# Decoder layer on eight cores: cross-attention in eight phases of four heads instead of four phases of eight

## The chip, the cores and the metric

The kernel runs on the 8 cores of one Trainium2 chip. Each core works on one element of the batch with all the weights, and the cores exchange nothing. A time is the device time of one execution, in microseconds (us), of its slowest core. The kernel before takes 280.89 us (median of 3 runs, 280.29 to 281.66).

A core has five engines, each with a queue of its own that it works off in order: TensorE (PE, matrix products into PSUM; PEld is its loading of stationary operands), VectorE (DVE), ScalarE (ACT), GpSimd (POOL) and SyncE (SP), which here issues every DMA.

## The reference

One decoder layer, pre-norm, on x of 8 x 256 x 256, every product of numbers in float32:

```python
x = x + self_attention(layernorm(x))        # 16 heads of 128, 4 key heads, sliding window of 64
x = x + cross_attention(layernorm(x), ctx)  # 16 heads of 16; ctx: 1601 keys
x = x + moe(layernorm(x))                   # 8 experts, the best 2 of each row

def attention(q, k, v):                     # inside cross_attention
    scores = jnp.einsum('bqhd,bkhd->bhqk', q, k) * scale
    probs = jax.nn.softmax(scores, axis=-1)
    return jnp.einsum('bhqk,bkhd->bqhd', probs, v)
q = rms_norm(linear(x, q_w, q_b), norm_q_w)
k = rms_norm(linear(ctx_txt, k_w, k_b), norm_k_w)            # text keys
k_img = rms_norm(linear(ctx_img, k_img_w, k_img_b), norm_k_img_w)
out = attention(q, k, v) + attention(q, k_img, v_img)        # 1344 text keys, 257 image keys
return linear(out, o_w, o_b)
```

So each query row has two softmaxes for each head, with a maximum of its own over the text keys and another over the image keys.

## The kernel before

One list, `SCHEDULE`, written out by `schedule()` (L170), sets the order of everything. Every entry is a tuple such as `("st", 5)`, and each engine goes through the same list and issues its part of an entry. `bank_uses()` (L252) gives each product's result one of the eight PSUM banks by turn, and semaphores per bank carry "full" and "read". What an engine waits for therefore holds up all that stands behind it in its own queue.

**Before the cross-attention steps.** Self-attention, and beside it the projection of the 1601 context keys (`ct`, `kv`, `kt`). Keys and queries are split into three bfloat16 parts; 112 rows (`KROWS`) of seven products of parts give a score in float32 quality. The split keys go to the tiles `ks01_made` (heads of groups 0 and 1; four heads are a group) and `ks23_wq` (groups 2 and 3) by 28 DMAs, seven for each group (`kd`, L530). The queries come in two tiles of 128 rows. A tile's chain is: product with `wo` (`o`, in four parts), layer norm (`x1`, `xa`), transpose (`xT`), query projection (`q`, `qsq`), split (`qr`), and for each group four products with the identity (`qx`, L706) that put the parts into `QS`.

**Maxima.** Before a group's softmax, the maximum of every query's scores is computed by products of `QS` with three chunks of 448 text keys and one of 257 image keys per head (`mx`, L718), each followed by a reduction on VectorE (L1113). Heads listed in `COPIED` (L116) go another way: ScalarE copies the three text chunks to bfloat16 (L918) and one VectorE instruction (`hm`, L1117) takes the maximum of all 1344. `mred` (L1123 to L1125) makes the negated maxima of a phase; `mpost` transposes them on TensorE (L722), VectorE casts them (L1131), and SyncE moves them by a DMA into rows 112 and 113 of `QS` (L534), where the score product adds them.

**The steps.** There are four phases, (half of the heads, query tile): `PHASES = [(0, 0), (1, 0), (0, 1), (1, 1)]`. A phase has 13 steps, one for each tile of 128 keys: `st` (8 score products of 128 x 128, L736), one exponential on ScalarE over 128 x 1024 (L925), `pv` (8 products with the values, L754; two instructions each in the trace; tile 10 holds text and image keys and has 16). TensorE's order is st(s), some maxima, pv(s-1), some maxima. The maxima of phase p+1 are spread over the steps of phase p from three steps before its start; all 32 units of phase 0 stand ahead of step 0, together with tile 1's chain and with filler products that write nothing of use (`warm`, L586). After a phase its sums are copied out (`oev`, L931), transposed and scaled (`otr`).

**After the steps.** Output projection of tile 1, layer norm, router and the experts. The experts' weights are loaded by SyncE from the first steps on (`wd`, L548), two at a time, and split by GpSimd (`ws`, L1281, L1287); a load waits for the split two experts earlier.

## Time and profile before

| | us |
|---|---|
| median of 3 runs | 280.89 |
| the profiled execution, its own time | 279.19 |
| span of its slowest cores (2 and 5) | 277.4 |
| span of core 4, the fastest | 274.5 |
| core 5: up to the last two parts of self-attention's output product | 105.2 |
| core 5: from there to step 0 | 30.4 |
| core 5: the 52 steps | 92.7 |
| core 5: after the last step | 49.1 |

TensorE is busy for 242.2 us of core 5's span (87%), VectorE for 153.0 (55%), ScalarE for 135.3 (49%), GpSimd for 68.6 (25%). Of the chain that ended last TensorE has 63%, VectorE 19%. All times of instructions below are of core 5, whose page the profile shows, unless another core is named. A span lies 1.8 us inside the execution's own time. Matrix products are pipelined, so the modelled ends of two neighbours overlap; what a group of them costs is read from one start to the next.

### The profile page before, as it was taken

The numbers are of one execution on the slowest core, as the hardware profiler recorded it, in microseconds if no ns is written. First come the engines' busy times: TensorE is split into PE (matmuls) and PEld (weight loads), VectorE is DVE, ScalarE is ACT, GpSimd is POOL, SyncE is SP. The second block draws the span as 40 slices with busy tenths as digits, with TensorE's granted clock in tenths as the row PEclk, the third lists the DMA queues.
The fourth block names the chain that finished last, engine by engine and source line by source line (L and its number), as shares of the span: only waits on it lengthen the run. The fifth ranks groups of instructions, "written<-read, shape, count | busy, mean of one in ns | idle before, by whom it ended". The sixth has DMA issues, their size and how long they took to land.

```text
span 277.4 us, 5783 instructions; the slowest of 8 cores (274.5 to 277.4 us)
## 1 busy us (share of the span) xinstructions
PE 242.2 (87%) x2324; PEld 174.0 (63%) x2324; DVE 153.0 (55%) x359; ACT 135.3 (49%) x267; POOL 68.6 (25%) x101
## 2 busy tenths in 40 slices
PE   1699999997879858879789799998977999999995
PEld 1276665676768646534355476676645764799995
DVE  0532248526873354498768968877840004275355
ACT  3032223485972243344485477668454770475231
POOL 6000330133140210024059700000569300009300
PEclk9999999999999999999999999999997999999999
DMA  5999970000002999999354040030032500000001
GB/s 134 246 311 257 280 204 0 2 0 2 0 0 61 137 132 133 130 135 117 105 137 116 2 116 2 0 119 0 4 107 85 156 2 0 0 2 0 2 0 38
DMA packets 18792, 22.73 MB, mean 82 GB/s; under 512 B 2411, under 2 KB 15404, under 8 KB 18766
## 3 DMA queue, kind: packets, MB, share of 16 engines
q1 hardware_dynamic: 18766, 22.37, 36.7%
q8 instruction: 18, 0.29, 0.5%
q14 instruction: 8, 0.07, 0.1%
HBM read 16.24 MB, written 0.26 MB: 60 GB/s over the span
## 4 chain that ended last, share of the span: by engine, by line
PE 63%; DVE 19%; issue 5%; DMA 4%; POOL 4%; ACT 3%; SPq 1%; DVEq 0%; ACTq 0%
PE psum L559 13%; PE psum L754 8%; PE psum L675 7%; PE psum L564 7%; PE psum L736 7%; PE psum L718 6%; PE psum L655 5%; DVE copied L1117 4%; DVE xmax L1113 3%; PE psum L586 3%; PE psum L645 2%; DMA X<-in_x 2%; DMA QS<-mT 2%; DVE PA L1030 2%; DVE ks_wq L1075 2%
## 5 line engine op out<-in xcount | busy, mean ns | idle before, releaser
L925 ACT ACTIVATE PX<-psum 128x1024 f32<-128x1024 f32 (+1 forms) x52 | 53.3, 1025 | 28.2 <-PE psum L736 27.7
L1113 DVE TENSOR_REDUCE xmax<-psum 128x1 f32<-128x448 f32 (+1 forms) x104 | 53.2, 557 | 14.3 <-PE psum L718 13.5
L1287 POOL TENSOR_TENSOR w3p<-w,w3p 128x512 fp32r<-128x512 f32 (+1 forms) x30 | 31.7, 1088 | 29.6 <-ACT w3p L943 29.1
L754 PE MATMUL psum<-PX,Vc 128*17 128x128 f32 (+1 forms) x896 | 35.2, 279 | 1.0 <-ACT PX L925 0.5
L675 PE MATMUL psum<-ks_made 128*128 128x512 f32 (+2 forms) x56 | 26.5, 632 | 3.0 <-DMA ks_made<-in_wT_v 2.5
L754 PEld LDWEIGHTS psum<-PX,Vc 128*17 128x17 f32 (+1 forms) x896 | 20.1, 97 | 10.4 <-issue 6.4
L559 PE MATMUL psum<-XT,w3p 128*128 128x256 f32 x192 | 24.2, 283 | 0.3 <-issue 0.3
L559 PEld LDWEIGHTS psum<-XT,w3p 128*128 128x128 f32 x192 | 23.4, 191 | 0.8 <-issue 0.8
L718 PE MATMUL psum<-ks_made,QS 112*128 112x448 bf16 x64 | 18.9, 337 | 1.5 <-ACT copied L918 0.7
L718 PE MATMUL psum<-ks_wq,QS 112*128 112x448 bf16 x64 | 18.8, 338 | 1.5 <-DVE xmax L1113 1.4
L586 PE MATMUL psum<-identb 128*128 128x512 bf16 x72 | 18.8, 379 | 0.0
L564 PE MATMUL psum<-XT,ks_wq 128*128 128x256 f32 x80 | 18.7, 380 | 0.0
L736 PE MATMUL psum<-QS,ks_wq 114*128 114x128 bf16 (+1 forms) x208 | 16.5, 224 | 2.4 <-DMA QS<-mT 2.4
L564 PEld LDWEIGHTS psum<-XT,ks_wq 128*128 128x128 f32 x80 | 15.0, 190 | 5.4 <-issue 3.5
L736 PEld LDWEIGHTS psum<-QS,ks_wq 114*128 114x128 bf16 (+1 forms) x208 | 13.2, 101 | 6.9 <-issue 5.6
L655 PE MATMUL psum<-wo,OT 128*128 128x256 f32 x64 | 14.9, 384 | 2.6 <-DVE OT L1036 2.6
L1223 POOL TENSOR_SCALAR pool_newton_v<-meanvar 128x1 f32<-128x1 f32 x3 | 0.6, 190 | 64.9 <-DVE meanvar L1157 38.9
L675 PEld LDWEIGHTS psum<-ks_made 128*128 128x128 f32 (+2 forms) x56 | 9.5, 188 | 11.1 <-issue 9.8
L736 PE MATMUL psum<-QS,ks_made 114*128 114x128 bf16 (+1 forms) x208 | 15.9, 219 | 0.5 <-DMA QS<-mT 0.5
L736 PEld LDWEIGHTS psum<-QS,ks_made 114*128 114x128 bf16 (+1 forms) x208 | 13.6, 99 | 3.3 <-issue 1.2
L1262 POOL TENSOR_TENSOR kp<-ks_wq,kp 128x512 bf16<-128x512 f32 (+2 forms) x7 | 7.7, 1095 | 31.6 <-ACT kp L888 31.6
L1137 DVE RECIPROCAL oinv<-psum 128x16 f32<-128x16 f32 x4 | 1.0, 258 | 25.7 <-PE psum L764 25.7
(161 smaller groups left out, 386.3 us busy)
## 6 DMA issues: line engine op xcount, KB each, us to landing
ks_made<-kp SPq DMA_DIRECT2D x14, 200.1 KB, 8.6
ks_wq<-kp SPq DMA_DIRECT2D x14, 200.1 KB, 18.1
ks_wq<-in_L_attn_Wq SPq DMA_DIRECT2D x4, 512.0 KB, 10.9
wo<-in_L_attn_Wo SPq DMA_DIRECT2D x1, 2048.0 KB, 12.0
w<-in_L_ffn_Wg SPq DMA_DIRECT2D x8, 256.0 KB, 3.0
w<-in_L_ffn_Wu SPq DMA_DIRECT2D x8, 256.0 KB, 3.6
w<-in_L_ffn_Wd SPq DMA_DIRECT2D x8, 256.0 KB, 4.6
ctxk<-in_ctx SPq DMA_DIRECT2D x1, 768.0 KB, 12.7
```

The lines of the kernel that those rows point to most:

```text
L559: mm = pe.matmul(dst, stationary(s_), moving(m_), start=first and k == 0, stop=last and k == 2)
L564: mm = pe.matmul(dst, w[:, f, head * HD:(head + 1) * HD], XT[:, f, :], start=(f == 0), stop=(f == FT - 1))
L586: pe.matmul(bank[b], identb[:, :], identb[:, :].unsqueeze(1).to_broadcast([P, 4, P]), start=True, stop=True)
L655: mm = pe.matmul(dst[:, 0:D], OT[:, h, t * P:(t + 1) * P], wo[:, h, :], start=(h == 0), stop=(h == HQ - 1))
L675: mm = pe.matmul(dst[r0:r1, :], ctxT[:, j % 2, f, i0 * P + r0:i0 * P + r1], xkv_w[i][:, f, :], start=(f == 0), stop=(f == FT - 1))
L718: pe.matmul(dst[:, 0:kn], QS[0:KROWS, g, h % 4, qt * P:(qt + 1) * P], KS[half][0:KROWS, h // 4, h % 4, k0:k0 + kn], start=True, stop=True) ...
L736: mm = pe.matmul(psum[0:kn, b + h // 4, (h % 4) * P:(h % 4 + 1) * P], KS[half][0:XROWS, h // 4, h % 4, t * P:t * P + kn], QS[0:XROWS, 2 * ...
L754: mm = pe.matmul(OBv[32 * r:32 * r + VW, v // (MIX + 1), gg * P:(gg + 1) * P], Vc[0:kn, v, HH * half + h, :], PX[0:kn, s % XP_RING, gg, r ...
L925: act.activation(PX[0:kn, s % XP_RING, :, :], psum[0:kn, b:b + 2, :], ACT.Exp, scale=float(XD) ** -0.5).then_inc(done, 1)
L1113: dve.tensor_reduce(xmax[:, ph, h, c:c + 1], src[:, 0:MAX_CHUNKS[c][1]], X_AXIS, ALU.max).then_inc(done, 1)
L1117: dve.tensor_scalar(text, text, NO_SCORE, NO_SCORE, ALU.max, ALU.max, accum_out=xmax[:, arg[0], arg[1], 0:1]).then_inc(copied_max, 1)
L1287: ins = pool.tensor_tensor(w3p[ex][:, 1, j, f, :], w3[:, ex % W_RAW, j, f, :], w3p[ex][:, 0, j, f, :].bitcast(F32), ALU.subtract)
```

## The change

There are now eight phases, (group of four heads, query tile), all groups of tile 0 first. A step holds two key tiles of four heads in place of one tile of eight, so a phase has seven steps, the last with one tile of 65 keys, and there are 56 steps. Two phases share the bank of sums, so `oev` and `otr` still come four times.

The 16 maxima of phase 0 stand ahead of step 0, without tile 1's layer norm, transpose, projection and queries, which now stand in the first phases (`xa` at step 2, `qr` at step 8, the last queries at step 17), and without fillers. Three maxima of phase 1 (`EARLY`) stand ahead of step 0 too; the others of phase p+1 are spread over seven steps that begin two steps before phase p. No maxima go by ScalarE's copy.

The negated maxima are written by one VectorE instruction behind the seven parts in `qparts`. `mpost` is now four products on TensorE of the last 18 columns of `qparts` (the last part and the two maxima) with the identity, into rows 96 to 113 of a bank, and one ScalarE copy of these 18 rows into `QS`. There is no DMA and no transpose of `mneg`.

```diff
-HH = NH // 2
-PHASES = [(0, 0), (1, 0), (0, 1), (1, 1)]
+GH = NH // NG
+PHASES = [(g, qt) for qt in range(NT) for g in range(NG)]
 NPH = len(PHASES)
-XSTEP = NPH * KT_TILES
+PSTEPS = -(-KT_TILES // 2)
+XSTEP = NPH * PSTEPS
...
-COPIED = [(0, 2, 3, 5, 6), (3,), (3,), (3,)]
+EARLY = 3
...
-    for e in some(len(early)):
-        ev += [e] + ([("warm", 4, 1)] if e[0] == "mx" else [])
-    ev += [("mred", 0), ("warm", 4, 13), ("mpost", 0), ("warm", 4, 8), ("qr", 1), ("wd", 0), ("wd", 1), ("wrd",), ("xb", 0), ("xb", 1)]
+    ev += [("v", NSTEP - 1), ("o", 1, 0), ("qx", 0, 0)] + some(4) + [("o", 1, 1)] + some(4) + [("qx", 0, 1), ("o", 1, 2)] + some(len(early))
+    ev += [("mred", 0), ("o", 1, 3), ("mpost", 0)] + maxima(1)[:EARLY] + [("x1", 1), ("wd", 0), ("wd", 1), ("wrd",)]
...
-        s0, s1 = max(0, KT_TILES * (ph - 1) - 3), KT_TILES * ph - 3
-        units = maxima(ph)
+        s0, s1 = max(0, PSTEPS * (ph - 1) - 2), PSTEPS * ph - 2
+        units = maxima(ph)[EARLY if ph == 1 else 0:]
...
         end[s1 - 1] += [("mred", ph)]
         end[s1] += [("mpost", ph)]
-    for at, steps in ((2, [("qx", 1, 0), ("qx", 1, 1)]), (4, [("qx", 1, 2), ("qx", 1, 3)])):
+    for at, steps in ((1, [("qx", 0, 2)]), (2, [("xa", 1)]), (3, [("xT", 1), ("xb", 0)]), (4, [("q", 1), ("qsq", 1)]), (6, [("qx", 0, 3), ("xb", 1)]),
+                      (8, [("qr", 1)])):
         end[at] += steps
+    for g in range(NG):
+        end[11 + 2 * g] += [("qx", 1, g)]
...
-                elif kind_ == "mpost":
-                    wait_read(sp, *e)
-                    half, qt = PHASES[arg[0]]
-                    sp.dma_start(QS[KROWS:XROWS, 2 * half:2 * half + 2, :, qt * P:(qt + 1) * P].rearrange("p g h n -> p (g h) n"),
-                                 mT[:, :]).then_inc(m_rows, 16)
...
                 elif kind_ == "mpost":
+
+                    g, qt = PHASES[arg[0]]
                     pe.wait_ge(mneg_ready, arg[0] + 1)
-                    pe.transpose(dst[0:2 * HH, 0:P], mneg[:, :], ident[:, :]).then_inc(done, 1)
+                    for h in range(GH):
+                        mm = pe.matmul(dst[TOPROW:XROWS, h * P:(h + 1) * P], qparts[:, qt, GH * g + h, TOPROW:XROWS], identb[:, :],
+                                       start=True, stop=True, tile_position=(0, TOPROW))
+                    mm.then_inc(done, 1)
...
-                    if t == 0:
-                        pe.wait_ge(m_rows, 16 * (ph + 1))
-                    for h in range(HH):
-                        mm = pe.matmul(psum[0:kn, b + h // 4, (h % 4) * P:(h % 4 + 1) * P], KS[half][0:XROWS, h // 4, h % 4, t * P:t * P + kn],
-                                       QS[0:XROWS, 2 * half + h // 4, h % 4, qt * P:(qt + 1) * P], start=True, stop=True)
+                    if s % PSTEPS == 0:
+                        wait_read(pe, "mpost", s // PSTEPS)
+                    for k, t in enumerate(step_tiles(s)):
+                        kn = key_count(t)
+                        for h in range(GH):
+                            mm = pe.matmul(psum[0:kn, b + k, h * P:(h + 1) * P], KS[g // 2][0:XROWS, g % 2, h, t * P:t * P + kn],
+                                           QS[0:XROWS, g, h, qt * P:(qt + 1) * P], start=True, stop=True)
...
-                elif kind_ == "mx" and arg[:2] in COPIES and arg[2] < NCHK - 1:
-                    i = COPIES.index(arg[:2])
+                elif kind_ == "mpost":
+                    g, qt = PHASES[arg[0]]
                     wait_full(act, *e)
-                    if i >= 2:
-                        act.wait_ge(copied_max, i - 1)
-                    act.activation(copied[:, i % 2, arg[2], :], src[:, 0:MAXN], ACT.Copy).then_inc(done, 1)
+                    act.activation(QS[TOPROW:XROWS, g, :, qt * P:(qt + 1) * P], src[TOPROW:XROWS, :].rearrange("p (h n) -> p h n", h=GH),
+                                   ACT.Copy).then_inc(done, 1)
...
-                    dve.tensor_reduce(mtop[:, 0, :], xmax[:, ph, :, 0:NCHK - 1], X_AXIS, ALU.max)
-                    link(dve.tensor_copy(mtop[:, 1, :], xmax[:, ph, :, NCHK - 1]))
-                    dve.tensor_scalar(mneg[:, :], mtop[:, :, :].rearrange("p k h -> p (k h)"), -1.0, None, ALU.mult).then_inc(mneg_ready, 1)
...
+                    g, qt = PHASES[ph]
+                    wait_all_read(dve, maxima(ph))
+                    dve.tensor_reduce(qparts[:, qt, GH * g:GH * (g + 1), KROWS:XROWS], xmax[:, ph, :, :, :], X_AXIS, ALU.max,
+                                      negate=True).then_inc(mneg_ready, 1)
```

How the order moves, at three places of TensorE's queue. In the names, `wo,OT` is self-attention's output product, `identb,qparts` the products that put queries into `QS`, `ks_made,QS` (128x448 and 128x257) the maxima, `QS,ks_made` and `QS,ks_wq` the scores, `PX,Vc` the values; L586 are the fillers. First, from the end of self-attention to the first maxima, before:

```order
L655 MATMUL psum<-wo,OT 128x256 x8
L645 MATMUL psum<-PT,V 128x256 x2
L706 MATMUL psum<-identb,qparts 112x128 x8
L655 MATMUL psum<-wo,OT 128x256 x4
L706 MATMUL psum<-identb,qparts 112x128 x8
L718 MATMUL psum<-ks_made,QS 128x448 x3
L718 MATMUL psum<-ks_made,QS 128x257
```

and now:

```order
L635 MATMUL psum<-PT,V 128x256 x4
L645 MATMUL psum<-wo,OT 128x256 x4
L696 MATMUL psum<-identb,qparts 112x128 x4
L706 MATMUL psum<-ks_made,QS 128x448 x3
L706 MATMUL psum<-ks_made,QS 128x257
L645 MATMUL psum<-wo,OT 128x256 x4
L706 MATMUL psum<-ks_made,QS 128x448 x3
```

The last product with the attention's values (`PT,V`) now stands before the output product, of which only a quarter (4 heads) stands ahead of the queries of group 0, and four maxima follow before the next quarter; the queries of the second group stand behind eight maxima. Second, TensorE from the last maxima of phase 0 to the first scores, before:

```order
L718 MATMUL psum<-ks_made,QS 128x257
L586 MATMUL psum<-identb 128x512 x14
L722 MATMUL psum<-ident,mneg 16x128
L586 MATMUL psum<-identb 128x512 x8
L736 MATMUL psum<-QS,ks_made 128x128 x8
L718 MATMUL psum<-ks_wq,QS 128x448 x3
```

and now:

```order
L706 MATMUL psum<-ks_made,QS 128x448 x3
L706 MATMUL psum<-ks_made,QS 128x257
L645 MATMUL psum<-wo,OT 128x256 x4
L713 MATMUL psum<-identb,qparts 18x128 x4
L706 MATMUL psum<-ks_made,QS 128x448 x3
L729 MATMUL psum<-QS,ks_made 128x128 x8
```

The 22 fillers around the transpose of the maxima (`ident,mneg`) are gone; in their place stand the last quarter of the output product, the four small products (18x128) and three maxima of phase 1. Third, TensorE where a new phase begins, before (phase 0 to 1):

```order
L754 MATMUL psum<-PX,Vc 17x128 x8
L722 MATMUL psum<-ident,mneg 16x128
L718 MATMUL psum<-ks_made,QS 128x448 x2
L736 MATMUL psum<-QS,ks_made 128x128 x8
L718 MATMUL psum<-ks_made,QS 128x257
L754 MATMUL psum<-PX,Vc 17x128 x16
L718 MATMUL psum<-ks_made,QS 128x448 x2
L736 MATMUL psum<-QS,ks_made 65x128 x8
L754 MATMUL psum<-PX,Vc 17x128 x8
L718 MATMUL psum<-ks_made,QS 128x448
L718 MATMUL psum<-ks_made,QS 128x257
L736 MATMUL psum<-QS,ks_wq 128x128 x8
```

and now (phase 3 to 4):

```order
L713 MATMUL psum<-identb,qparts 18x128 x4
L706 MATMUL psum<-ks_made,QS 128x448 x2
L729 MATMUL psum<-QS,ks_wq 65x128 x4
L706 MATMUL psum<-ks_made,QS 128x257
L747 MATMUL psum<-PX,Vc 17x128 x12
L706 MATMUL psum<-ks_made,QS 128x448
L729 MATMUL psum<-QS,ks_made 128x128 x8
```

From the maxima's transpose or the small products to the first scores of the next phase there were two groups of eight scores and 24 value products; there are now four scores (the tile of 65 keys) and twelve value products.

## Rows read from the trace of the kernel before

**Rows 1.** Spans and mean granted TensorE clock of two cores.

```profile
core 4: 274.5 us, clock 1.000
core 5: 277.4 us, clock 0.993
```

**Rows 2.** Windows of core 5 by stage; first row names the columns.

```profile
core 5: us, PE busy (x) PEld busy (x) DVE busy (x) ACT busy (x) POOL busy (x), PEclk, DMA share, GB/s
105.22:135.59 30.37, 26.12 (x131) 15.32 (x132) 21.64 (x47) 12.29 (x27) 4.41 (x14) 1.00 0.89 114
135.59:162.17 26.58, 23.23 (x370) 14.84 (x371) 21.00 (x42) 16.88 (x22) 15.49 (x12) 1.00 0.40 107
162.17:183.70 21.53, 21.36 (x367) 14.11 (x365) 17.90 (x39) 15.17 (x18) 0.00 (x0) 1.00 0.14 41
209.40:228.27 18.87, 17.83 (x348) 12.46 (x349) 1.05 (x4) 13.80 (x15) 7.78 (x7) 0.91 0.29 86
```

**Rows 3.** Timeline of core 5 ahead of steps: start, us, engine, line, operation, [idle].

```profile
105.22 3.69 PE L655 MATMUL psum<-wo,OT 128*128 128x256 f32 x16 [0.88 <-DVE OT L1036]
...
106.62 0.88 ACT L906 ACTIVATE qparts<-qparts 128x256 bf16<-128x256 bf16 x2 [0.16 <-DVE qparts L1105]
...
109.61 0.61 PE L706 MATMUL psum<-identb,qparts 128*112 128x128 bf16 x8
...
132.75 0.17 DVE L1125 TENSOR_SCALAR mneg<-mtop 128x16 f32<-128x16 f32 x1 [0.19 <-DVE mtop L1124]
...
133.06 0.27 PE L722 MATMUL psum<-ident,mneg 128*16 128x128 f32 x1 [0.75 <-DVE mneg L1125]
...
135.59 0.61 PE L736 MATMUL psum<-QS,ks_made 114*128 114x128 bf16 x8 [0.53 <-DMA QS<-mT]
```

**Rows 4.** Groups by line and shape, core 5: busy us, mean ns, idle before.

```profile
L718 PE MATMUL psum<-ks_made,QS 112*128 112x448 bf16 x48 | 15.8, 357 | 1.1 <-ACT copied L918 0.7 <-DVE xmax L1113 0.2
...
L911 ACT ACTIVATE QS<-psum 112x512 bf16<-112x512 f32 x8 | 4.5, 596 | 5.3 <-PE psum L706 5.2
...
L706 PE MATMUL psum<-identb,qparts 128*112 128x128 bf16 x32 | 2.7, 222 | 0.9 <-ACT copied L918 0.6 <-DVE xmax L1113 0.3
...
L699 PE MATMUL psum<-xq_w,XT 128*128 128x256 f32 x8 | 2.1, 388 | 0.4 <-ACT XT L892 0.4
...
L777 PE MATMUL psum<-xo_w,attnT 128*128 128x256 f32 x8 | 2.1, 388 | 0.1
...
L1123 DVE TENSOR_REDUCE mtop<-xmax 128x8 f32<-128x24 f32 x4 | 0.7, 178 | 0.4
```

**Rows 5.** Timeline of core 5: maxima on VectorE in one unbroken row.

```profile
136.43 4.74 DVE L1113 TENSOR_REDUCE xmax<-psum 128x1 f32<-128x448 f32 x9 [0.81 <-PE psum L718]
```

**Rows 6.** Timeline of core 5 where phases 1 and 3 begin.

```profile
158.06 0.27 PE L722 MATMUL psum<-ident,mneg 128*16 128x128 f32 x1 [1.63 <-DVE mneg L1125]
...
204.15 0.27 PE L722 MATMUL psum<-ident,mneg 128*16 128x128 f32 x1 [0.96 <-DVE mneg L1125]
...
205.43 0.62 SPq L534 DMA_DIRECT2D QS<-mT  x1
...
209.40 0.61 PE L736 MATMUL psum<-QS,ks_wq 114*128 114x128 bf16 x8 [2.41 <-DMA QS<-mT]
```

**Rows 7.** Timeline of core 4: start and end of the last phase.

```profile
208.01 0.61 PE L736 MATMUL psum<-QS,ks_wq 114*128 114x128 bf16 x8 [1.62 <-DMA QS<-mT]
...
225.39 0.82 PE L586 MATMUL psum<-identb 128*128 128x512 bf16 x3
```

**Rows 8.** Windows of core 5, columns as in rows 2.

```profile
101.00:104.00 3.00, 1.58 (x10) 1.10 (x9) 1.50 (x4) 0.99 (x3) 1.17 (x4) 1.00 1.04 130
...
213.00:215.00 2.00, 2.00 (x24) 1.34 (x22) 0.69 (x3) 1.02 (x1) 1.92 (x3) 0.50 0.94 265
```

**Rows 9.** Page, part 6 (issue to landing), and SyncE's timeline of core 5.

```profile
ks_wq<-kp SPq DMA_DIRECT2D x14, 200.1 KB, 18.1
...
134.54 0.40 SPq L548 DMA_DIRECT2D w<-in_L_ffn_Wg  x1
```

134 lines of the change are left out of this document (52 added, 82 removed).

## The prediction, made blind

> **What bounds the kernel now.** I read the spans of the cores first, then the windows by stage, then the timeline at the borders of the stages. The spans [rows 1] differ by 2.9 us, and the clock differs with them: core 4 kept 1.000, core 5 had 0.993. The windows of core 5 [rows 2] show what the change touches. From 105.22 to 135.59 no step runs; TensorE is busy 26.12 of 30.37 us, but part of that is filler. From 135.59 to 228.27 run the 52 steps, 92.68 us. In phase 1 (162.17 to 183.70) TensorE is busy 21.36 of 21.53 us: it is the bound there, with VectorE at 17.90 and ScalarE at 15.17. Phase 0 took 26.58 us for the same 13 steps and phase 3 18.87 without any maxima, so something besides TensorE's work is paid in both. The timeline says what: TensorE waited 1.63 us for the negated maxima ahead of phase 1 and 0.96 ahead of phase 3, and then 2.41 us for the DMA that brings them to `QS` [rows 6]. That DMA was issued at 205.43, behind three loads of expert weights on the same queue, and the first scores began at 209.40. After this wait core 5's clock was at 0.50 from 213 to 215 [rows 8], the lower of its two levels (1.2 GHz). Core 4 waited 1.62 us at the same place [rows 7] and lost no clock in its whole span: its phase 3 took 208.01 to 225.39, 17.38 us, so the lower clock cost core 5 18.87 - 17.38 = 1.49 us.
>
> **Ahead of step 0.** Removed: 16 of 32 maxima units, tile 1's chain, 15 copies, five bfloat16 maxima, fillers, the DMA. The new path begins where the queries are split: ScalarE ends at 106.62 + 0.88 = 107.50 [rows 3]. Before, the queries' products began only at 109.61, behind the output product and the last value product; now a quarter of that product (0.92 of 3.69 us) ends at 106.14, and the queries are next. One hand-off between engines I take as 0.14 us (132.92, end of the negation, to 133.06). Then: hand-off 0.14; four products 0.34 (an eighth of 2.7 us for 32); hand-off 0.14; ScalarE's copy 0.60; hand-off 0.14; first maximum product 0.36; hand-off 0.14 [rows 4]: 109.36. From there VectorE sets the pace: 9 maxima in 4.74 us, 0.527 each [rows 5], 16 are 8.43: 117.79. TensorE's side (16 products, the other three quarters, the second queries) needs less and has four banks. Then the one reduction 0.18 and hand-off 0.14, four small products 0.34 and hand-off 0.14, the copy of 18 rows 0.60 and hand-off 0.14: step 0 at 119.3 in place of 135.59, 16.3 us earlier. The copy of 18 rows is not in the trace: between nothing and the 0.60 of 112 rows with as many columns I take the latter. The four products of 18 columns lie between 0.30, half of eight score products [rows 3], and the 0.34 of four from the queries' group; I take 0.34.
>
> **The steps.** Scores and values are the same products in another grouping (eight to a full step), and the exponentials are 48 of 1024 columns and 8 of 512, so the clean phase 1 is the model: 21.53 us hold 13 tiles of eight heads, 32 maxima, one output transposition. Two new phases hold the same, one new phase 10.77.
> - seven phases with maxima: 7 x 10.77 = 75.4
> - the last without: half of core 4's 17.38, 8.7
> - three maxima went ahead; one costs (21.53 - 17.38)/32 = 0.13: -0.4
> - seven times four small products 0.34, less the 3.5 transposes of 0.27 [rows 6] in the model: +1.4
> - tile 1's chain: query projection, half of 2.1, and six of the eight query groups, 6 x 0.34: +3.1
> - tile 0's output projection, as before, half of 2.1: +1.05 [rows 4]
>
> That is 89.25 us of TensorE. Waits: the three borders of before cost 1.63, nothing and 0.96, mean 0.9; VectorE's tail there shrinks from three dependent operations to one of 0.18, about 0.5 less, so 0.4 at seven borders: 2.8. Phase 0 was 26.58 - 21.53 = 5.05 longer than the model; without its border of 1.63 and four query groups (1.36) 2.06 remain, from three engines sharing three banks in the tile 1 chain; the chain is there again, so 2.1. Sum 94.15, against 92.68. The steps end at 213.45 instead of 228.27: 14.8 us.
>
> What was removed from VectorE and ScalarE in the steps about cancels: per 21.53 us VectorE has 32 maxima (16.9) and the rest of its old 17.90, ScalarE loses three copies and gains two of 18 rows. Neither reaches TensorE. What is behind the new waits: the products of `mpost` wait on TensorE, and all scores and values queue behind them; the copy waits on ScalarE between two exponentials, and the four scores and twelve values ahead of the next phase are its cover. If it were bare, it is 0.60 + 0.28 for seven borders, 6.2 us.
>
> After the steps nothing changes in order. The weights: the load of the third expert's weights waits for a split, not for the steps, and the first load waits for the last keys, seen at 134.54 [rows 9], as before; the fifth and sixth splits wait for a step that comes some 15 us earlier. So the 49.1 us behind stay.
>
> Sum: 279.19 - 14.8 = 264.4 for an execution like the profiled one; that one lies 1.70 under the median of the runs, so for a median 266.1, and I say 266.0.
>
> **The clock ahead of step 0.** In the trace TensorE at 1.58 of 3.00 us busy kept clock 1.00 (101 to 104), and what preceded the fall was a bare wait of 2.41 us [rows 8, 6]; 1.62 on core 4 was not enough. By my times the longest bare wait of the new front is 1.5 us (106.14 to 107.64), then 0.9 for the copy; in the 13.2 us from 106.14 to step 0 TensorE does three quarters of the output product (2.8), the queries (0.7), 19 maxima (at most 6.8) and the small products (0.3), 10.6. So I expect the clock to hold, but not by much. The Trainium skill speaks against removing the fillers: in "TensorE: Matmul & The Clock Gate" (What's actually happening) the throttled state is the default and activity releases it, so products that only keep the engine active are worth something. By that rule the front would fall to the lower clock; by the rows it keeps the upper one. No stretch before shows this mixture, so both stay in the account below.
>
> **Rivals.**
> 1. The clock falls ahead of step 0. For it: the fillers are gone. Against: rows 8. While VectorE sets the pace the slower products hide behind 0.527 each; bare are the four small products, the last quarter of the output product and the first steps, some 3.5 us of work at half speed: 269.5.
> 2. The early phases are bound by VectorE and ScalarE together, with tile 1's chain in them: each of the first two loses what phase 0 lost against phase 1 over 13 steps, 5.05 us, in place of 2.1 for both: +8, 274 at worst, some 270 as its middle. For it: three banks are shared by the maxima, the chain and the small products. Against: phase 1 at 17.90 of 21.53 on VectorE without a wait.
> 3. The keys come too late. Their DMAs ran until 134.5 in this trace, 18.1 us from issue to landing in the middle of the second half [rows 9], and TensorE now wants group 2 at step 5, about 128, and group 3 at step 12, about 140. At the 130 GB/s of rows 8 the seven transfers of a group, 200.1 KB each, take 10.8 us, so landing in order group 2 is there by 123.7. If all landed together at 134.5, TensorE would wait 6.5 us, and the clock would fall as at 209: +8, 274.
> 4. Slower than before: the seven borders. Each has a chain VectorE, TensorE, ScalarE, TensorE: 0.18 + 0.34 + 0.60 + 3 x 0.14 = 1.54; with two maxima of arrears on VectorE 2.6 us bare, and a clock that falls at each, 1.49: 4.1 x 7 = 28.7 in place of 2.8: 292. It decides from (14.8 + 2.8)/7 = 2.5 us at each border. For it: seven borders in place of three, and 2.41 bare did lower the clock. Against: the border ahead of phase 2 cost nothing, and the cover of twelve values and four scores stands between.
> 5. The front does not bind as told: for instance VectorE's first maxima wait for TensorE's quarters, and the 16.3 us shrink to the 1.5 that the steps take back: no change. Nothing in the rows speaks for it.
>
> **How the numbers follow.** Forecast 0.60, rival 1 0.15, rival 2 0.11, rival 3 0.07, rival 4 0.05, rival 5 0.02. The low end: all waits in the steps gone (4.9) and the border products at a quarter of their price (1.8): 259.3, so 259. The high end holds rivals 1, 2 and 3: 275. Outside lie rival 4, rival 5 and a tail, under 0.2 together. Faster than before by over 0.5% (1.4 us, about what a measurement here can tell from none): 0.92; within it 0.03; slower 0.05.
>
> **What would show it.** In the profile after: the first scores at about 119 on a core whose output product starts at 105.2; 16 maxima in one row of some 8.4 us; no SyncE DMA into `QS`; phases of about 10.8 us with TensorE busy nearly throughout; clock 1.00 in the steps on all cores, and spans of the eight cores closer together. The steps should take 93 to 96 us. It would be wrong if scores begin after 122, if TensorE shows waits of over 1 us for the 18-row copy at most borders, if it waits for keys at step 5, or if the stretch behind the steps is not 49 us.

## The result, and the profile after

The changed kernel takes 269.69 us (median of four runs, 268.29 to 271.61) where the kernel before took 280.59 beside it: ratio 0.9613, 95% interval 0.9541 to 0.9685, 10.9 us less. The forecast was 266.0, with a range of 259 to 275. In some executions a core or a die runs longer than in the others; the times here are medians over all executions of a kernel, the ratios and mean spans leave such executions out. The profiled execution took 268.29 us; its spans and clocks, as in [rows 1]:

```profile
core 1: 263.2 us, clock 1.000
...
core 5: 264.4 us, clock 0.994
core 6: 263.5 us, clock 1.000
core 7: 266.5 us, clock 0.993
```

The windows of core 5, with the columns of [rows 2]: the front, the steps in three pieces, and what lies behind them.

```profile
106.14:120.20 14.06, 12.21 (x64) 8.18 (x63) 10.52 (x24) 2.98 (x6) 0.00 (x0) 1.00 1.05 125
120.20:137.90 17.70, 16.87 (x262) 11.18 (x261) 14.56 (x31) 11.12 (x15) 4.36 (x14) 1.00 0.82 115
137.90:147.00 9.10, 6.78 (x92) 4.46 (x89) 5.79 (x14) 5.99 (x9) 5.76 (x5) 0.81 0.52 143
147.00:215.26 68.26, 66.31 (x1151) 44.61 (x1150) 48.38 (x101) 47.79 (x58) 26.96 (x27) 1.00 0.23 72
215.26:264.40 49.14, 45.65 (x348) 40.40 (x344) 24.45 (x61) 17.91 (x25) 9.34 (x12) 1.00 0.02 6
```

From the output product to step 0 there are 14.06 us in place of 30.37, at clock 1.00. The output product itself starts 0.92 us later than in [rows 3], so step 0 comes 15.4 us earlier. The steps take 17.70 + 9.10 + 68.26 = 95.06 us in place of 92.68. Behind them stand 49.14, as before (277.4 - 228.27 = 49.13). One piece of the steps stands out: from 137.9 to 147 TensorE is busy 6.78 of 9.10 us at a clock of 0.81.

The front of core 5 in the timeline (start, us, engine, line, operation, idle before it and its releaser), TensorE with ScalarE's split of the queries and VectorE's first 16 maxima, for comparison with [rows 3]:

```profile
105.17 1.13 PE L635 MATMUL psum<-PT,V 128*128 128x256 f32 x4 [0.78 <-DVE OT L1027]
106.14 1.89 PE L645 MATMUL psum<-wo,OT 128*128 128x256 f32 x8
...
106.66 0.88 ACT L898 ACTIVATE qparts<-qparts 128x256 bf16<-128x256 bf16 x2 [0.15 <-DVE qparts L1096]
...
109.03 0.84 PE L706 MATMUL psum<-ks_made,QS 112*128 112x448 bf16 x4 [0.78 <-ACT QS L903]
109.42 2.02 DVE L1103 TENSOR_REDUCE xmax<-psum 128x1 f32<-128x448 f32 x4 [1.73 <-PE psum L706]
109.70 1.89 PE L645 MATMUL psum<-wo,OT 128*128 128x256 f32 x8
...
111.83 2.02 DVE L1103 TENSOR_REDUCE xmax<-psum 128x1 f32<-128x448 f32 x4 [0.39 <-PE psum L706]
...
114.52 3.94 DVE L1103 TENSOR_REDUCE xmax<-psum 128x1 f32<-128x448 f32 x8 [0.68 <-PE psum L706]
...
118.93 0.38 PE L713 MATMUL psum<-identb,qparts 128*18 128x128 bf16 x4 [0.32 <-DVE qparts L1108]
...
120.20 0.61 PE L729 MATMUL psum<-QS,ks_made 114*128 114x128 bf16 x8
```

The last value product is now the first thing in that row. It begins at 105.17, when its one PSUM bank is free, about where the output product began before (105.22), and holds TensorE to 106.14; this is why the output product is late. From there to the scores are 14.06 us, against 119.3 - 105.22 = 14.08, but not by the steps that were worked out: a quarter of the output product takes 1.89 us, and VectorE's row of maxima has gaps of 0.39 and 0.68 us behind the quarters.

The piece that stands out, on core 7, the slowest: VectorE's split of tile 1 (five instructions), ScalarE's copies of it (L898), the exponentials (L916), and TensorE.

```profile
140.07 0.48 DVE L1091 SCALAR_TENSOR_TENSOR qraw<-qraw,q_rstd,norm_q 128x256 f32<-128x256 f32 x1
...
140.91 0.63 ACT L898 ACTIVATE qparts<-qparts 128x512 bf16<-128x512 bf16 x1 [1.90 <-DVE qparts L1093]
141.70 0.88 ACT L898 ACTIVATE qparts<-qparts 128x256 bf16<-128x256 bf16 x2 [0.16 <-DVE qparts L1096]
142.48 1.92 ACT L916 ACTIVATE PX<-psum 128x1024 f32<-128x1024 f32 x2
...
143.54 1.06 PE L747 MATMUL psum<-PX,Vc 128*17 128x128 f32 x16 [2.32 <-ACT PX L916]
...
143.54:146.98 3.44, 3.44 (x43) 1.97 (x43) 1.25 (x2) 1.87 (x2) 3.08 (x3) 0.55 0.49 150
```

ScalarE stood idle 1.90 us at the head of its queue, waiting for VectorE, with an exponential's scores already made; two exponentials then ran one behind the other, and TensorE waited 2.32. Afterwards its clock was mostly at the lower of its two levels (the last row is a window: 0.55 of full over 3.44 us, all busy, so 0.45 x 3.44 = 1.5 us lost). All eight cores show this wait at 2.32 to 2.33 us; the clock fell on five of them and stayed at 1.000 on cores 1, 4 and 6.

### The profile page after: what moved, and what is told of

Its sections match the earlier page's. It is cut to its first block, busy times and chain, and to the rows that moved or that the text cites. A ratio compares the mean times of both kernels' runs of the same rounds, so it can differ in the third digit from the quotient of the medians.

```text
span 266.5 us, 5727 instructions; the slowest of 8 cores (263.2 to 266.5 us)
## 1 busy us (share of the span) xinstructions
PE 235.9 (89%) x2312; PEld 172.1 (65%) x2312; DVE 153.9 (58%) x359; ACT 128.8 (48%) x255; POOL 68.6 (26%) x101
## 4 chain that ended last, share of the span: by engine, by line
PE 72%; DVE 15%; issue 4%; ACT 4%; DMA 3%; POOL 1%; SPq 1%; ACTq 0%; DVEq 0%
PE psum L552 13%; PE psum L747 11%; PE psum L706 8%; PE psum L665 7%; PE psum L557 7%; PE psum L729 7%; PE psum L645 5%; DVE xmax L1103 4%; DMA X<-in_x 3%; PE psum L576 3%; PE psum L635 2%; ACT PX L916 2%; DVE PA L1021 2%; DVE ks_wq L1066 2%; PE psum L625 1%
## 5 line engine op out<-in xcount | busy, mean ns | idle before, releaser
L1103 DVE TENSOR_REDUCE xmax<-psum 128x1 f32<-128x448 f32 (+1 forms) x128 | 68.3, 570 | 17.8 <-PE psum L706 17.1
L916 ACT ACTIVATE PX<-psum 128x1024 f32<-128x1024 f32 (+1 forms) x56 | 53.6, 961 | 20.2 <-PE psum L729 19.6
L747 PE MATMUL psum<-PX,Vc 128*17 128x128 f32 (+1 forms) x896 | 35.8, 279 | 3.3 <-ACT PX L916 2.5
L706 PE MATMUL psum<-ks_wq,QS 112*128 112x448 bf16 x64 | 20.3, 346 | 0.6 <-ACT QS L908 0.5
L729 PE MATMUL psum<-QS,ks_made 114*128 114x128 bf16 (+1 forms) x208 | 16.7, 223 | 0.0
L729 PEld LDWEIGHTS psum<-QS,ks_made 114*128 114x128 bf16 (+1 forms) x208 | 14.3, 101 | 2.7 <-issue 0.2
L1240 POOL TENSOR_TENSOR kp<-ks_wq,kp 128x512 bf16<-128x512 f32 (+2 forms) x7 | 7.7, 1096 | 31.6 <-ACT kp L880 31.6
L1042 DVE TENSOR_TENSOR ctxk<-psum,ks_made 128x256 f32<-128x256 f32 (+2 forms) x14 | 5.9, 421 | 16.1 <-PE psum L665 14.3
L645 PEld LDWEIGHTS psum<-wo,OT 128*128 128x128 f32 x64 | 11.8, 190 | 3.4 <-DVE OT L1027 1.2
```

The source lines that it names most:

```text
L645: mm = pe.matmul(dst[:, 0:D], OT[:, h, t * P:(t + 1) * P], wo[:, h, :], start=(h == 0), stop=(h == HQ - 1))
L706: pe.matmul(dst[:, 0:kn], QS[0:KROWS, g, h, qt * P:(qt + 1) * P], KS[g // 2][0:KROWS, g % 2, h, k0:k0 + kn], start=True, stop=True).then_i ...
L729: mm = pe.matmul(psum[0:kn, b + k, h * P:(h + 1) * P], KS[g // 2][0:XROWS, g % 2, h, t * P:t * P + kn], QS[0:XROWS, g, h, qt * P:(qt + 1) ...
L747: mm = pe.matmul(OBv[32 * h:32 * h + VW, v // (MIX + 1), (g % 2) * P:(g % 2 + 1) * P], Vc[0:kn, v, GH * g + h, :], PX[0:kn, s % XP_RING, k ...
L916: act.activation(PX[0:kn, s % XP_RING, 0:nt, :], psum[0:kn, b:b + nt, :], ACT.Exp, scale=float(XD) ** -0.5).then_inc(done, 1)
L1103: dve.tensor_reduce(xmax[:, ph, h, w, i:i + 1], src[:, 0:MAX_CHUNKS[c][1]], X_AXIS, ALU.max).then_inc(done, 1)
```

## Experiments

Twelve kernels. Each differs from the kernel named in its edit alone; of an edit the lines, or parts of lines, that say what it does are shown, and "..." stands for the others. "Front" is the time from the output product of tile 1 (its first instruction) to the first scores, 14.06 us on every core of the changed kernel. "Mean of cores" is the mean span of the eight cores over those executions of a kernel that its ratio takes; it is steadier than the time, which the latest core sets. It is 276.3 to 276.7 for the kernel before, measured again beside the runs on four chips, and 264.6 for the changed one. A and B (and C) are the theories that each expectation names.

**1. ScalarE's copies two steps later** (`late_copies`).

```diff
-(8, [("qr", 1)])                       # VectorE's five and ScalarE's three
+(8, [("qr", 1)]), (10, [("qc", 1)])    # qr: VectorE alone; qc: ScalarE's copies
-        end[11 + 2 * g] += [("qx", 1, g)]
+        end[12 + 2 * g] += [("qx", 1, g)]
...
-                elif kind_ == "qr":
+                elif e in (("qr", 0), ("qc", 1)):
```

> The changed kernel, with ScalarE's three copies of tile 1's split queries entered two steps later (behind step 10 instead of step 8, where VectorE's own five instructions stay), and the four transpositions that read them one step later each. Nothing else differs. Theory A (the stall of 2.32 us on PE in the second phase comes from ScalarE's queue: these copies wait there for VectorE, and the exponentials stand behind them): the stall goes, no wait of PE for an exponential over 0.5 us is left between 136 and 155, PE's clock stays at 1.00 there on all eight cores, the steps last 91.5 to 93.5 us instead of 94 to 96, and the time is 265 to 267.5 (2.3 to 4 below the changed kernel's 269.7). Rival B (VectorE's crowd of that stretch, sixteen maxima and the five instructions, holds the exponentials or the maxima wherever the copies stand): a wait of 1.5 us or more is left within 2 us of the same place and the time is within 1 of 269.7. Rival C (the clock falls by itself, from the work ahead): the wait goes and the clock falls all the same, the time is 267 to 268.5.

266.37 us, ratio to the kernel before 0.9464 (0.9387 to 0.9541), mean of cores 262.9. The profile has clock 1.000 on all eight cores, and the steps take 92.7 to 94.3 us on them (93.6 to 96.0 in the changed kernel). The wait for an exponential is gone; on core 7 this is left at the place:

```profile
139.15 1.23 ACT L898 ACTIVATE qparts<-qparts 128x512 bf16<-128x512 bf16 x3
...
139.88 0.36 PE L706 MATMUL psum<-ks_wq,QS 112*128 112x448 bf16 x1 [0.94 <-DVE xmax L1103]
```

Theory A holds for the exponential's wait of 2.32 us and, with it, for the clock: C, under which it would have fallen all the same, is out. Something of B remains: 0.94 us for VectorE's maxima behind its five instructions, so that the steps gained 1.7 us on the mean of the cores (95.0 to 93.3). Core 5 shows 2.08 there, and why, on VectorE and GpSimd:

```profile
139.06 0.30 DVE L1096 CAST qparts<-xn 128x256 bf16<-128x256 f32 x1
139.39 1.56 DVE L1098 TENSOR_TENSOR qparts<-xn,qparts 128x256 bf16<-128x256 f32 x1
...
139.20 1.47 POOL L1259 CAST w3p<-w 128x1536 fp32r<-128x1536 f32 x1 [5.73 <-DMA w<-in_L_ffn_Wd]
```

The fifth instruction takes 0.42 to 0.43 us on the other seven cores. Here GpSimd began its first split of expert weights at 139.20, just before it. That was not in any theory, and the next run shows it in full.

**2. The whole split at step 15** (`split_at_15`).

```diff
-(8, [("qr", 1)])
+(15, [("qr", 1)])
-        end[11 + 2 * g] += [("qx", 1, g)]
+        end[18 + 2 * g] += [("qx", 1, g)]
```

> The changed kernel, with the whole entry of tile 1's split (VectorE's five instructions and ScalarE's three copies together) moved from step 8 to step 15, and the four transpositions that read it from steps 11, 13, 15, 17 to 18, 20, 22, 24. Theory A (the queue of ScalarE): the same wait of 2.0 to 2.5 us appears about 12 us later, at steps 16 to 18, and none at steps 9 to 11; the time stays within 1.5 us of 269.7. Rival B (the stretch at steps 9 to 11 is bound by VectorE anyway): a wait of over 1 us is left at steps 9 to 11, and the one at steps 16 to 18 is under 1 us.

275.28 us, a single execution (mean of cores 270.9). The wait is where A puts it and none for the split is left at steps 9 to 11, but it is 5.8 to 6.9 us long, and it ends with VectorE (L1121, behind the five in VectorE's queue), not with an exponential. Both theories missed the size, and A named ScalarE's queue alone. VectorE and GpSimd on core 6, and the wait:

```profile
152.80 1.22 DVE L1091 SCALAR_TENSOR_TENSOR qraw<-qraw,q_rstd,norm_q 128x256 f32<-128x256 f32 x1
154.05 1.24 DVE L1093 CAST qparts<-qraw 128x256 bf16<-128x256 f32 x1
155.32 1.36 DVE L1095 TENSOR_TENSOR xn<-qraw,qparts 128x256 f32<-128x256 f32 x1
156.72 1.43 DVE L1096 CAST qparts<-xn 128x256 bf16<-128x256 f32 x1
158.19 1.44 DVE L1098 TENSOR_TENSOR qparts<-xn,qparts 128x256 bf16<-128x256 f32 x1
...
150.92 1.47 POOL L1259 CAST w3p<-w 128x1536 fp32r<-128x1536 f32 x1
152.47 3.94 POOL L1265 TENSOR_TENSOR w3p<-w,w3p 128x512 fp32r<-128x512 f32 x3
...
160.72 0.56 PE L706 MATMUL psum<-ks_wq,QS 112*128 112x448 bf16 x1 [6.53 <-DVE attn L1121]
```

The five took 6.7 us where the changed kernel's took 1.9. Each lasts about as long as one of GpSimd's (3.94 / 3 = 1.31, or 1.47). The maxima, which VectorE reads from PSUM, kept their 0.6 and 0.4.

**3. The same, with GpSimd behind VectorE** (`split_15_pool_behind`).

```diff
                     if ex < W_OWN + 2:
+                        if ex == 0:
+                            pool.wait_ge(q_parts, 6)
                         pool.wait_ge(load_w[ex % W_RAW], 48 * (ex // W_RAW + 1))
```

> The run with tile 1's split entered behind step 15, with one wait more: GpSimd begins its first split of expert weights only when VectorE has done the five instructions of tile 1's split (later ones follow as before). In the run without it these five took 6.7 us (1.22 to 1.44 each) beside GpSimd's weight split, where the changed kernel's took 1.97 (0.29 to 0.48 each) ahead of it, while maxima read from PSUM kept their 0.62 and 0.42. Theory A (VectorE and GpSimd hold each other up at SBUF, so the five are slow only beside it): they take 2.0 to 2.3 us again, the wait of 5.8 to 6.9 us on PE falls to 2.0 to 2.8 (what is left is ScalarE's queue), and the time falls from 275.3 to 269 to 271.5. Rival B (the five are slow for another reason at that place, such as the clock or what PE and ScalarE write then): they stay at 5 us or more and the time at 274 to 276.

268.94 us (267.12 to 270.76; mean of cores 264.5). On core 7:

```profile
151.47 0.47 DVE L1091 SCALAR_TENSOR_TENSOR qraw<-qraw,q_rstd,norm_q 128x256 f32<-128x256 f32 x1
151.98 0.29 DVE L1093 CAST qparts<-qraw 128x256 bf16<-128x256 f32 x1
...
153.59 1.46 POOL L1261 CAST w3p<-w 128x1536 fp32r<-128x1536 f32 x1 [17.46 <-DVE qparts L1098]
...
154.60 0.36 PE L706 MATMUL psum<-ks_wq,QS 112*128 112x448 bf16 x1 [1.74 <-DVE attn L1121]
```

The five are back at 0.29 to 0.47 each and the wait at 1.74: A, with wait and time a little under its ranges (2.0 to 2.8 and 269 to 271.5). At the same place of the schedule only GpSimd was moved. What is left of the wait still ends with VectorE (L1121) and not with an exponential, while ScalarE's copies stood idle 2.01 us beside it; this run does not part the two queues, run 1 does. The Trainium skill has the mechanism: in "SBUF — State Buffer" (Who interferes with whom) VectorE's operations with two inputs from SBUF, and its casts where they use both of its ports, contend with GpSimd for a shared port pair, and whichever comes second blocks fully until the other's instruction ends, while a reduction never does on this chip. The trace agrees: 1.22 to 1.44 us in run 2 instead of 0.29 to 0.48 for the five, no change for the maxima.

**4. Rows of maxima by DMA** (`rows_by_dma`): the old transposition, VectorE's cast and SyncE's DMA in place of the small products and the 18-row copies, nothing else.

```diff
-                    for h in range(GH):
-                        mm = pe.matmul(dst[TOPROW:XROWS, h * P:(h + 1) * P], qparts[:, qt, GH * g + h, TOPROW:XROWS], identb[:, :],
-                                       start=True, stop=True, tile_position=(0, TOPROW))
-                    mm.then_inc(done, 1)
+                    pe.transpose(dst[0:2 * GH, 0:P], mneg[:, :], ident[:, :]).then_inc(done, 1)
...
+                    sp.dma_start(QS[KROWS:XROWS, g, :, qt * P:(qt + 1) * P], mT[:, :]).then_inc(m_rows, 16)
```

> The changed kernel with one part undone: the rows of maxima go the old way (transposition of the eight sums, VectorE's cast, a DMA into the two rows of QS), at the same places of the schedule; the small products and ScalarE's 18-row copies are gone. Theory A (the new rows' way carries about 2 us ahead of step 0 and keeps the seven borders covered): step 0 is 1.2 to 2.2 us later, each border shows a wait of PE for the DMA of 0.3 to 1.2 us (the DMA has one step of 1.7 us ahead of it), in all 4 to 9 us, and the time is 273.5 to 279, more if the clock falls at the borders. Rival B (the rows' way is hidden but for the first phase): step 0 is 1.2 to 2.2 later, the borders show under 0.3 each, and the time is 270.5 to 272.5. Rival C (it makes no difference): within 0.7 of 269.7.

290.88 us, ratio 1.0352 (1.0259 to 1.0445): slower than before the change. No theory had that. Core 0, scores and SyncE's queue:

```profile
137.65 1.01 PE L732 MATMUL psum<-QS,ks_made 114*128 114x128 bf16 x8 [16.97 <-DMA QS<-mT]
...
100.50 9.52 SPq L530 DMA_DIRECT2D ks_wq<-kp  x14
120.28 0.67 SPq L534 DMA_DIRECT2D QS<-mT  x1
137.43 0.39 SPq L547 DMA_DIRECT2D w<-in_L_ffn_Wg  x1
```

The DMA of 2 KB was issued at 120.28 and TensorE had its rows at 137.65. The load of weights in the last row waits for the last of the key transfers, so these had landed by 137.43. On seven of the eight cores the scores begin 0.20 to 0.22 us behind that load; on core 3 they begin 0.09 before it. The rows' DMA landed with the key transfers issued ahead of it, whenever it was issued. The same sign stands in the kernel before: on its cores 0, 2, 4 and 6 the scores begin 0.22 us behind the first weight load, on the other four 1.0 to 1.1 behind it, there with VectorE's maxima as the last. Two floors lay at nearly the same time ahead of step 0. At the seven borders, for which A gave 0.3 to 1.2 us each and 4 to 9 in all, the waits for the DMA are 0.17 to 0.91, together 2.45 us on core 0. The second phase has besides a wait of 6.3 to 7.5 us for an exponential: VectorE's five, in later steps, met GpSimd's split (5.9 to 7.1 us for the five); run 5 takes that apart.

**5. The same, with GpSimd behind VectorE** (`rows_by_dma_pool_behind`; the edit of run 3).

> The run with the rows of maxima by DMA, with the same one wait of GpSimd behind VectorE's split of tile 1. Theory A (the loss of 21 us in that run is 13.5 to 17 of step 0, whose DMA stands behind the fourteen key transfers in the queue, and about 5 of GpSimd's weight split falling on VectorE's five instructions, because later steps met it): the wait of 6.3 to 7.5 us in the second phase falls to 2.0 to 2.8, step 0 keeps its wait of 13 to 17, and the time is 284.5 to 287. Rival B (the DMA of the rows causes both): the second wait stays over 5 us and the time at 289 to 291.

286.73 us (286.13 to 287.99; mean of cores 282.7). The wait of 6.3 to 7.5 us in the second phase falls to 2.33, step 0 keeps a wait of 13.4 to 16.9: A. The border ahead of phase 2 now waits 1.1 to 3.5 us for its DMA on seven cores. So the new way of the rows is worth 18 us of mean span in the changed kernel (282.7 - 264.6, the first with GpSimd held back), the clock that the long waits cost included (0.957 to 0.970 on the cores).

**6. 32 maxima ahead of step 0** (`maxima_32`).

```diff
-    early = maxima(0)
+    early = maxima(0) + maxima(1)
...
-    ev += [("mred", 0), ("o", 1, 3), ("mpost", 0)] + maxima(1)[:EARLY] + [("x1", 1), ("wd", 0), ("wd", 1), ("wrd",)]
+    ev += [("mred", 0), ("o", 1, 3), ("mpost", 0)] + [("x1", 1), ("wd", 0), ("wd", 1), ("wrd",)]
...
-        units = maxima(ph)[EARLY if ph == 1 else 0:]
+        units = [] if ph == 1 else maxima(ph)
```

> The changed kernel with the halving of the maxima ahead of step 0 undone: the sixteen maxima of the second phase also stand ahead of step 0 (32 in all, as many as the kernel before had there, all of them reduced by VectorE from PSUM), and the first phase holds none. The small products, the deferred chain and the missing fillers stay. Theory A (two floors stood ahead of step 0, VectorE's maxima and the rows' DMA behind the key transfers, and both had to go): step 0 is 8.4 us later (16 more at 0.527), 22 to 23 us behind the output product's first instruction instead of 14.1; about 4 us come back in the first phase, which no longer holds thirteen maximum products; the time is 272.5 to 276. Rival B (the rows' way alone set step 0): step 0 is under 3 us later and the time under 271.

279.24 us, over A's 272.5 to 276. The front is as A has it, 21.9 to 22.5 us, but the steps are 98 long, with a wait of 6.3 to 7.4 us: the split of tile 1, eight microseconds later, now meets GpSimd's (its five instructions took 6.4 us on the mean of the cores). In the changed kernel the last of them had begun before GpSimd's first on every core, by 0.09 us on core 1 (139.79 and 139.88) and by 3.0 on core 2.

**7. The same, with GpSimd behind VectorE** (`maxima_32_pool_behind`).

> The run with 32 maxima ahead of step 0, with GpSimd's first weight split behind VectorE's split of tile 1, as in the two earlier runs with that wait. In the run without it step 0 came 8.0 to 8.4 us later, as worked out, but a wait of 6.3 to 7.4 us stood in the second phase, VectorE's five instructions taking 6.4 us beside GpSimd's. Theory A (that collision is why 279.2 was measured instead of 272.5 to 276): the five take 2.0 to 2.2, the wait falls to 2.0 to 2.6, and the time is 273.5 to 276. Rival B (the 32 maxima cost the whole 9.5 by other means, the clock above all): the wait falls and the time stays at 277 to 279.

274.89 us, ratio 0.9779 (0.9713 to 0.9844), mean of cores 270.8; the wait is 2.32 to 2.33: A. The halved maxima are worth 6.2 us of mean span (270.8 - 264.6). Not all of it is the 8 us: ahead of step 0 the clock fell, on core 0 as in this window (us, TensorE busy, clock, and DMA's two columns), and on this core not at all between 127 and 220. Before it fell, from 116 to 118, TensorE was busy 1.34 of 2.00 us there, between maxima that VectorE worked off without a gap.

```profile
120.00:127.00 7.00, 6.24 (x20) 0.66 1.05 125
```

**8. Tile 1's chain ahead of step 0** (`tile1_ahead`).

```diff
-    ev += [("mred", 0), ("o", 1, 3), ("mpost", 0)] + maxima(1)[:EARLY] + [("x1", 1), ("wd", 0), ("wd", 1), ("wrd",)]
...
+    ev += [("x1", 1)] + some(4) + [("xa", 1)] + some(2) + [("xT", 1)] + some(2) + [("q", 1), ("qsq", 1)]
+    ev += [("mred", 0), ("mpost", 0), ("qr", 1)] + maxima(1)[:EARLY] + [("wd", 0), ("wd", 1), ("wrd",), ("xb", 0), ("xb", 1)]
...
-                      (8, [("qr", 1)])):
+    for at, steps in ((1, [("qx", 0, 2)]), (6, [("qx", 0, 3)])):
```

> The changed kernel with another part undone: tile 1's chain (statistics, normalization, transposition, projection, split, adding of the bias) is put back ahead of step 0, among the sixteen maxima as it stood in the kernel before; the small products, the halved maxima and the missing fillers stay. Theory A (the deferral is worth little by itself: it takes 1.4 us of VectorE and a queue of ScalarE from the front and gives 2.3 us and the clock back in the second phase): step 0 is 2 to 4 us later, with 1 to 2 us more lost at the first exponential behind the copies, no wait over 1 us between 136 and 150, clock 1.00 on all cores, and the time is 268 to 272. Rival B (the deferral is what brings the front forward): step 0 is 6 us or more later and the time is over 274.

272.57 us, ratio 0.9667 (0.9597 to 0.9737), mean of cores 268.7. The front is 17.7 to 19.0 us, 3.6 to 4.9 more; there are no waits of a microsecond in the second phase, but one of 3.1 to 3.9 in the first steps, for VectorE, which stood waiting 2.49 us for GpSimd's root with maxima behind it, and the clock fell on every core (0.975 to 0.987). In the front it is between A and B, in the time near A's end; the deferral is worth 4.1 us of mean span, with the stall that it brings.

**9. The kernel before with the chain deferred alone** (`before_deferred`).

```diff
-    ev += some(5) + [("warm", 4, 5), ("xa", 1)] + some(2) + [("xT", 1)] + some(2) + [("q", 1), ("qsq", 1)]
+    ev += some(5) + [("warm", 4, 5)] + some(4)
...
-(2, [("qx", 1, 0), ("qx", 1, 1)]), (4, [("qx", 1, 2), ("qx", 1, 3)])
+(1, [("xa", 1)]), (2, [("xT", 1), ("xb", 0)]), (3, [("q", 1), ("qsq", 1)]), (4, [("xb", 1)]), (6, [("qr", 1)]),
+(8, [("qx", 1, 0)]), (9, [("qx", 1, 1)]), (15, [("qx", 1, 2)]), (17, [("qx", 1, 3)])
```

> The kernel before with one part of the change alone: tile 1's chain (normalization, its transposition and projection, the split, the adding of the bias) is taken from ahead of step 0 and put behind steps 1 to 8 of the first phase, its four transpositions into steps 8 to 17; the 32 maxima ahead of step 0, their fillers and the rows by DMA stay. Theory A (the chain holds only about 1.4 us of VectorE ahead of the first sums, and its copies block ScalarE's queue in the first phase as they do in the changed kernel): step 0 is 1.5 to 4 us earlier, 1 to 4 us are lost again in the first phase, and the time is 278 to 281.5, so that most of the gain of 11 comes from the halved maxima and the rows. Rival B (the chain's absence from the front is what brings the gain): step 0 is 8 us or more earlier and the time is under 275.

291.15 us, ratio 1.0363 (1.0289 to 1.0438). Both theories missed. Step 0 hardly moved: it stands 28.8 to 31.6 us behind the output product's first instruction (30.4 to 31.6 before), because the rows' DMA sets it, on six cores 0.2 us behind the first weight load. The second half of the first phase lost 5.6 us to the same collision (6.1 us for VectorE's five).

**10. The same, with GpSimd behind VectorE** (`before_deferred_pool_behind`).

> The kernel before with tile 1's chain alone moved into the first phase, with the same wait of GpSimd. In the run without it step 0 stood where the kernel before has it, 29 to 31.5 us behind the output product's first instruction, VectorE's five took 6.1 us beside GpSimd's split, and the time was 291.2. Theory A (the collision is the larger part of the 10.6 us lost): the wait of 5.6 us falls to under 1.5, step 0 stays, and the time is 283 to 287. Rival B (the chain in steps of one key tile and eight heads loses by itself): 288 to 291.

288.88 us over five executions, 287.83 over the three that the ratio takes (1.0218, 1.0151 to 1.0285; mean of cores 282.9 for run 9's 286.4). The wait fell from 5.64 to 1.48, as A says; the time came down 3.3 us and lies between A's range and B's. The early steps of the kernel before have no room on VectorE for the chain: the next maxima are late as well (1.3 to 2.2 us for the negation at the first border). What else is lost there I did not take apart.

**11. Four spreading edits** (`spread`).

```diff
-(8, [("qr", 1)])
+(7, [("qh", 1)]), (9, [("qr", 1)]), (11, [("qc", 1)])   # qh: VectorE's first two
-        end[11 + 2 * g] += [("qx", 1, g)]
+        end[13 + 2 * g] += [("qx", 1, g)]
-(36, [("ln3a", 0)]), (37, [("cT", 0)])
+(38, [("ln3a", 0)]), (40, [("cT", 0)])
...
```

and GpSimd's wait of run 3.

> The changed kernel with four edits: VectorE's split of tile 1 in two entries (first two instructions behind step 7, the other three behind step 9), ScalarE's three copies behind step 11, the transpositions of them from step 13 on; GpSimd's first weight split waits for VectorE's five; the normalization and transposition of tile 0 behind steps 38 and 40 instead of 36 and 37. Theory A (each of the waits of PE that are left in the run with late copies, 0.94 to 2.08 us on VectorE's maxima and 0.81 on the normalization, stands for work queued too closely, and the spread of its times from 265.4 to 270.9 comes from GpSimd's start falling on VectorE's five in some executions): both waits go to under 0.4, the clock is 1.00 on all cores, and the median is 264 to 265.5 with the times within 1.5 us of each other. Rival B (PE's own work is the bound there, and the waits only move): 266 to 267.

266.22 us, ratio 0.9445 (0.9389 to 0.9500), mean of cores 261.7. The waits for VectorE are gone and the steps take 91.4 to 93.2 us, 1.3 less on average than in run 1; the time does not show it, since in the profiled execution core 5 began its output product at 110.31, core 7 at 104.78. The times still spread by 3.2 us, so GpSimd's start was not the reason for that. A holds for the waits and fails for the spread, and the median is in B's range; but the mean of the cores is 1.2 us lower than in run 1, so the waits did not just move.

**12. Shorter parts in the front** (`spread_halves`): run 11, with the output product in eight parts.

```diff
-    ev += [("v", NSTEP - 1), ("o", 1, 0), ("qx", 0, 0)] + some(4) + [("o", 1, 1)] + some(4) + [("qx", 0, 1), ("o", 1, 2)] + some(len(early))
...
+    ev += [("v", NSTEP - 1), ("o", 1, 0), ("o", 1, 1), ("qx", 0, 0)] + some(4) + [("o", 1, 2)] + some(2) + [("o", 1, 3)] + some(2)
+    ev += [("qx", 0, 1), ("o", 1, 4)] + some(2) + [("o", 1, 5)] + some(len(early))
...
```

> The run with the four spreading edits, and ahead of step 0 the output product of tile 1 in parts of two heads instead of four (0.95 us each instead of 1.89), with two maximum products between them. Theory A (VectorE's two gaps of 0.39 and 0.68 us among the first maxima, both on PE, come from the long parts): the gaps go under 0.2 together, step 0 stands 13.1 to 13.5 us behind the output product's first instruction instead of 14.06, and the mean over the cores is 0.5 to 1 us lower than in the run without it (median 265 to 266.3, which the latest core sets). Rival B (the gaps only move, or the front is held by the copies of ScalarE): 14.0 to 14.2 and no difference.

264.71 us, ratio 0.9402 (0.9328 to 0.9476), mean of cores 261.2: the lowest here, though 0.5 under run 11 is no more than the scatter between executions. The front is 13.39 us on core 5, in A's range, and VectorE's gaps are 0.30 together (A: under 0.2): the long parts were what held the maxima. The steps of core 5, with the columns of [rows 2], are nearly all TensorE's own work:

```profile
119.70:211.12 91.42, 88.47 (x1501) 59.27 (x1501) 67.44 (x145) 64.50 (x81) 37.01 (x45) 1.00 0.38 89
```

## Why the prediction was right, and where it missed

**The front.** The stretch came out at 14.06 us for 14.08, and that is luck. The sum starts from ScalarE's split of the queries, which ended where it was put (106.66 + 0.88 = 107.54, for 107.50), and the first maximum's reduction began at 109.42 for 109.36; the value product ahead of the output product, which the sum left out, hardly reached that far. The step that failed is the price of the output product's quarters. The prediction took a quarter as 0.92 of 3.69 us, but the row of 3.69 in [rows 3] holds two of the four parts; a quarter takes 1.89. So VectorE waited 0.39 and 0.68 us for maxima that stood behind the quarters, and the 16 maxima took 9.04 us (109.42 to 118.46) for 8.43. With 0.06 us ahead of them and 0.2 from their end to step 0 this makes the 0.9 us by which step 0 is late. Run 12, with shorter parts, gets 0.67 us of it back.

**What the front was worth, part by part.** The prediction read the rows' DMA by its wait in the trace (0.53 ahead of step 0, 2.41 at phase 3), and the expectation of run 4 still gave it 1.2 to 2.2 us of step 0. That reading was wrong and by luck did no harm, since the change removes the DMA and half of the maxima together: with the DMA kept, 16 maxima instead of 32 leave step 0 about where it was (133.0 to 138.1 in run 4, 135.5 to 139.2 before). A queue's wait read from a trace holds only for the moment at which it was entered; the key transfers behind rival 3 were priced for TensorE, not for the transfer queued behind them.

**The steps.** Forecast 94.15, measured 95.06 on core 5 (93.6 to 96.0 on the cores). TensorE's work was put at 89.25; on the cores that kept full clock (1, 4 and 6) it is 88.4 to 88.8. Border waits were put at 2.8: on core 5 a copy of 18 rows cost 0.45, two maxima 0.34, and the evacuation of the outputs 0.7 (three times). Tile 1's chain was put at 2.1 for three shared banks. It cost 2.3 and some 1.4 more for the clock (busy 16.87 + 6.78 + 66.31 = 89.96, less 88.6), and the cause was another: ScalarE's queue (run 1). Tile 0's last normalization cost 0.8 that was not in the sum. So the sum is near because terms that were too high stand against terms that were too low or missing. What was missing in the method is to name, for each instruction that is moved, what stands behind it on its own engine; the prediction did that for the 18-row copies and not for these three.

**The median.** Core 5 came out at 264.4 where the sum gives 277.4 - 14.8 = 262.6: 0.9 for the front and 0.9 for the steps. The slowest core is 2.1 later than that, core 7, which began its output product at 108.29; that difference between cores was not forecast. The median lies 1.4 over the profiled execution, for which 1.7 was added. From 266.1: 0.9 + 0.9 + 2.1 - 0.3 gives 269.7.

**The rivals.** 1, the clock ahead of step 0: it stayed at 1.00 with TensorE busy 12.21 of 14.06 us. The rule of the Trainium skill ("TensorE: Matmul & The Clock Gate", What's actually happening), read as a need for the fillers, would have had it fall; the trace decides against that reading for this front. In run 7, where the same front without fillers holds 32 maxima, the clock did fall ahead of step 0 (0.66 from 120 to 127), so the rule's case is not far from here, and what parts the two fronts is the number of maxima. The prediction's own reason, that 1.62 us on core 4 of the kernel before was not enough to lower it, does not carry over to other cores: there the clock fell on cores 0 and 3 (0.64 and 0.68 from 212 to 216) behind waits of 1.57 and 1.43. 2, VectorE and ScalarE in the early phases: it happened in part, as ScalarE's queue, at 3.7 us on core 5 with the clock, not 4 to 8. 3, late keys: no wait at step 5 on any core. 4, bare borders: none over 0.5 us. 5, VectorE's maxima waiting for TensorE's quarters: it happened in small, the 0.39 and 0.68 us above, for which the prediction saw nothing in the rows.

**The signs.** Two of them failed: the clock in the steps was not 1.00 on all cores but fell on five, and the spans are no closer together (263.2 to 266.5 us; 274.5 to 277.4 before).

**What was not seen at all.** GpSimd's weight split slows VectorE's split of tile 1 from 1.9 to between 5.9 and 7.1 us, and where they meet the kernel loses 3 to 6 us (runs 2 and 3: 6.3, with one execution of run 2; 4 and 5: 4.2; 6 and 7: 4.4; 9 and 10: 3.3). In the changed kernel they pass each other by 0.1 to 3.0 us. A forecast that placed GpSimd's work in time, as it placed the others', would have named this as its widest risk.
